# Routing the second expert layer in three parts instead of two

**Trace summary.** The page is one execution under the profiler, slowest core; times in us unless marked ns, Lnnn a source line. Parts: engine busy times, 40 slices in busy tenths (PEclk is TensorE's granted clock), DMA queues, the critical chain, the costliest instruction groups (busy, mean ns, idle before and its releaser), DMA issues.

```text
span 223.6 us, 3554 instructions
## 1 busy us (share of the span) xinstructions
PE 137.3 (61%) x1003; PEld 121.4 (54%) x1003; DVE 112.7 (50%) x550; ACT 72.7 (33%) x231; POOL 92.6 (41%) x113
## 2 busy tenths in 40 slices
PE   0001529999999910987779882000029999999910
PEld 0000319999999910355457661000019999999900
DVE  1898802343558410555687789980002564646510
ACT  2028003435353400244464736220003444343400
POOL 8140177777000005857701031577700346464560
PEclk9999999999999995699999998555556999999985
DMA  4999469698897990111100000127449999893000
GB/s 133 292 372 295 144 252 325 153 353 264 271 382 276 281 237 26 47 38 35 47 1 0 1 3 1 40 103 272 155 133 294 307 307 319 279 366 140 3 3 0
DMA packets 28131, 38.85 MB, mean 174 GB/s; under 512 B 3380, under 2 KB 21721, under 8 KB 28112
## 3 DMA queue, kind: packets, MB, share of 16 engines
q1 hardware_dynamic: 23248, 31.83, 43.0%
q0 software_dynamic: 2752, 5.74, 8.8%
q10 hardware_dynamic: 2112, 1.05, 1.6%
HBM read 12.06 MB, written 9.25 MB: 95 GB/s over the span
## 4 chain that ended last, share of the span: by engine, by line
PE 45%; DVE 20%; POOL 13%; DMA 8%; issue 7%; ACT 2%; SPq 2%; POOLq 1%; ACTq 0%; DVEq 0%
PE bank L575 20%; PE bank L586 18%; POOL sorted L368 5%; POOL rs L343 3%; POOL yin L357 3%; PE bank L557 3%; DVE norm L720 2%; DVE stats L714 2%; DMA rows<-in_L_attn_x 2%; DMA sorted<-ybuf 2%; DMA xin<-y,source 2%; DVE mv L727 2%; PE bank L546 1%; DMA sorted<-rows,pos 1%; ACT norm L476 1%
## 5 line engine op out<-in xcount | busy, mean ns | idle before, releaser
L377 POOL DMA_INDIRECT out<-ybuf,xin x23 | 22.6, 984 | 31.9 <-DVE ybuf L1013 28.2
L448 ACT ACTIVATE xt<-bank 128x128 f32<-128x128 f32 x46 | 13.1, 285 | 62.1 <-PE bank L557 62.0
L350 POOL DMA_INDIRECT xin<-y,source x23 | 22.3, 968 | 20.4 <-DVE source L929 13.7
L557 PE MATMUL bank<-ident,xin 128*128 128x128 f32 x46 | 13.9, 303 | 26.0 <-DMA xin<-sorted 20.5
L357 POOL DMA_INDIRECT yin<-sorted,pos x16 | 15.7, 979 | 33.3 <-DMA sorted<-ybuf 29.2
L997 DVE TENSOR_SCALAR hid<-bank,blocks 128x128 f32<-128x128 f32 x32 | 9.0, 343 | 33.8 <-PE bank L575 32.4
L343 POOL TENSOR_TENSOR rs<-var,minus_half 128x2 f32<-128x2 f32 (+3 forms) x10 | 11.6, 1159 | 30.6 <-DVE var L732 30.6
L575 PE MATMUL bank<-xt,blocks 128*128 128x128 f32 x128 | 21.7, 325 | 0.0
L557 PEld LDWEIGHTS bank<-ident,xin 128*128 128x128 f32 x46 | 7.1, 154 | 26.8 <-DMA xin<-sorted 20.8
L575 PEld LDWEIGHTS bank<-xt,blocks 128*128 128x128 f32 x128 | 20.2, 240 | 0.3 <-ACT xt L448 0.3
L425 ACT ACTIVATE rows<-rows,shift,rstd 128x128 f32<-128x128 f32 x32 | 12.6, 480 | 21.2 <-DVE shift L755 21.2
(11 more groups left out here) (168 smaller groups left out, 296.1 us busy)
## 6 DMA issues: line engine op xcount, KB each, us to landing
stage<-blocks SPq DMA_DIRECT2D x18, 578.0 KB, 4.3
spare<-blocks SPq DMA_DIRECT2D x12, 578.0 KB, 4.8
sorted<-empty_row SPq DMA_DIRECT2D x1, 2990.0 KB, 15.0
xin<-sorted SPq DMA_DIRECT2D x23, 130.0 KB, 3.3
blocks<-in_L_ffn_W SPq DMA_DIRECT2D x4, 512.0 KB, 8.0
blocks<-in_L_ffn_W SPq DMA_DIRECT2D x8, 256.0 KB, 8.2
sorted<-ybuf SPq DMA_DIRECT2D x23, 64.0 KB, 5.6
rows<-in_L_attn_x SPq DMA_DIRECT2D x4, 256.0 KB, 4.0
```

What stands on the lines that cost most here:

```text
L350: G.indirect_dma_start(xin[:, t % XIN, 0:D], None, y_d, bass.IndirectOffsetOnAxis(ap=source[:, t:t + 1].bitcast(U32), axis=0)).then_inc(xi ...
L377: G.indirect_dma_start(out_d.rearrange("b s d -> (b s) d"), bass.IndirectOffsetOnAxis(ap=xin[:, t % XIN, ID:ID + 1].bitcast(U32), axis=0), ...
L448: A.activation(xt[:, t % 3], xt_ps[t % 2], ACT.Copy).then_inc(s["xt_copied"], 1)
L557: T(xt_ps[t % 2], xin[:, t % XIN, 0:D], ident32[:]).then_inc(s["xt_done"], 1)
```

**Old kernel.**

| what | value |
|---|---|
| time, median of 3 runs | 225.47 us (224.8 to 226.66) |
| the profiled execution | 225.33 us, its span 223.6 us |
| PE, DVE, POOL busy | 61%, 50%, 41% of the span |
| chain that ended last, by engine | PE 45%, DVE 20%, POOL 13%, DMA 8%, issue 7% |
| second layer's first PE product | at 166.40 us of the span |
| a load of one extra tile's weights, 578 KB | 4.3 us from issue to landing (median of 18) |
| issues of the scatters, line 368 | 16, of 977 ns each |

**Computes.**

```python
x = x + 0.5 * ffn(layernorm(x))
x = x + attention(layernorm(x))      # linear attention with elu + 1, within a batch
x = x + 0.5 * ffn(layernorm(x))

def ffn(x):                          # E = 8 experts, hidden size 512
    expert = mod(floor(x @ wr + br), 8)
    y_e = relu(x @ W1[e] + b1[e]) @ W2[e] + b2[e]
    return y_e of the token's own expert
```

**Modification.** The second layer is routed in parts of 8, 6 and 2 tiles (batches 0 to 3, 4 to 6, 7). The first part's routing begins one turn earlier, and its steps are spread over turns 6 to 8 by a table of step counts. A new `route_next` serves the second and the third part; it keeps counts and bases for each part, and the third part adds the shift of tokens that fall in a tile added by the second. `te` is written by the last part. POOL does `root` for the second part after two scatters, and for the third after four. SP waits for one more routing signal before the first weights of the second layer.

```diff
-HT = 10
-PARTS = ((0, 0, TT), (1, 0, HT), (1, HT, TT))
+HT = 8
+PARTS = ((0, 0, TT), (1, 0, HT), (1, HT, TT - PER_BATCH), (1, TT - PER_BATCH, TT))
...
-            sp.wait_ge(routed, 4)
+            sp.wait_ge(routed, len(PARTS) + 1)
             for x in range(2):
                 weights(1, x)
...
             root(FIRST2)
+            dispatch(1, 0, 2)
             root(FIRST2 + 1)
-            dispatch(1, 0, 1)
+            dispatch(1, 2, 4)
             root(FIRST2 + 2)
-            dispatch(1, 1)
+            dispatch(1, 4)
             dispatch(2)
+            dispatch(3)
...
-            for b in range(HALF_BATCHES, B):
-                act.wait_ge(rstd_ready, FIRST2 + 2)
-                rows_normal(1, b)
+            for p, t0, t1 in ((p, t0, t1) for p, (f, t0, t1) in enumerate(PARTS) if p >= 2):
+                act.wait_ge(rstd_ready, FIRST2 + p)
+                for b in range(t0 // PER_BATCH, t1 // PER_BATCH):
+                    rows_normal(1, b)
...
-                if i == HALF_TURN + 2:
-                    rank_tokens(1)
...
+                if i == HALF_TURN + 1:
+                    rank_tokens(1)
             rank_tokens(2)
+            rank_tokens(3)
...
-            def second_bases():
-            def route_second(p):
+            def bases(q):
+            def route_next(p):
...
+                if p == 3:
+                    V.tensor_tensor(by_expert(older0, p), by_expert(rank, p), spread(newer_from[1][:], p), ALU.is_ge)
...
+                if p == 3:
+                    V.tensor_tensor(by_expert(older, p), by_expert(older0, p), spread(adj[2][:], p), ALU.mult)
...
+                if p == 3:
+                    V.tensor_tensor(slot1[:, 0:n], slot1[:, 0:n], older[:, 0:n], ALU.add)
...
+                if p == len(PARTS) - 1:
+                    V.tensor_scalar(te[:, f], te_sum[p][:], float(E - 1), None, ALU.min).then_inc(routed, 1)
...
+            def second_part_routing():
+                yield from inverse_root_levels(FIRST2 + 1)
+                dve.wait_ge(rstd_ready, FIRST2 + 2)
+                yield from route_experts(2)
+                yield from route_next(2)
+                yield from bases(2)
...
+            SLOTS = {HALF_TURN: (1, 1, 1, 2, 1), HALF_TURN + 1: (1, 1, 2, 2, 0), HALF_TURN + 2: (2, 3, 3, 3, 0),
+                     TURNS - 1: (4, 4, 0, 0, 0)}
...
+                    run(side)
+                    dve.wait_ge(x2_ready, B - 1)
+                    stats_of = signal(tile_stats(2, PER_BATCH * (d + 1), PER_BATCH))
+                    tile_dots(PER_BATCH * (d + 1), PER_BATCH)
                     dve.wait_ge(dve_step, stats_of)
+                    step(aggregate(2, HT, TT - PER_BATCH - HT))
                     add_eps(2, HT, TT - PER_BATCH - HT)
+                    raw_key(2)
+                    side = second_part_routing()
...
-            tile_dots(TT - 2 * PER_BATCH, 2 * PER_BATCH)
-            second_bases()
-            raw_key(2)
-            inverse_root(FIRST2 + 1, pieces=2)
-            dve.wait_ge(rstd_ready, FIRST2 + 2)
-            run(route_experts(2))
-            route_second(2)
+            dots_of = signal(tile_dots(TT - PER_BATCH, PER_BATCH))
+            run(side)
+            dve.wait_ge(dve_step, dots_of)
+            raw_key(3)
+            inverse_root(FIRST2 + 2)
+            dve.wait_ge(rstd_ready, FIRST2 + 3)
+            run(route_experts(3))
+            run(route_next(3))
             ffn(1)
```

More of the change, by code:

```diff
@@ L117, in build @@
             sb(n, [P, E * TT]) for n in ("beyond", "newer0", "newer", "slot0", "slot1", "slot2", "slot3"))
[L119 to L124, removed]
+        PER_PART = range(len(PARTS))
+        cnt, extra_end, past = ([sb(f"{n}{p}", shape) for p in PER_PART]
+                                for n, shape in (("cnt", [P, E]), ("extra_end", [P, E]), ("past", [P, NX, E])))
+        extra = [sb(f"extra{p}", [P, E], I32) for p in PER_PART]
+        start, end0, newer_from, adj, adj_base, te_sum, te_before = (
+            [sb(f"{n}{p}", [P, w]) for p in PER_PART]
+            for n, w in (("start", E), ("end0", E), ("newer_from", E), ("adj", E), ("adj_base", E), ("te_sum", NX), ("te_before", NX)))
+        cnti, cnt_new, rank_base0, rank_base, first_new, added_end, start0 = (
+            sb(n, [P, E], I32 if n == "cnti" else FP32)
+            for n in ("cnti", "cnt_new", "rank_base0", "rank_base", "first_new", "added_end", "start_diff"))
+        te_new = sb("te_new", [P, NX])
+        older0, older = sb("older0", [P, E * TT]), sb("older", [P, E * TT])
         posf, pos, pos1 = sb("posf", [P, TT]), sb("pos", [P, TT], I32), sb("pos1", [P, TT], I32)
@@ L129, in build @@
         source = sb("source", [P, NT], I32)
-        past, tef, te0, tef2 = sb("past", [P, NX, E]), sb("tef", [P, NX]), sb("te0", [P, NX]), sb("tef2", [P, NX])
         te = sb("te", [P, 2, NX], I32)
@@ L812, in route_first @@
                 V.tensor_copy(tot[:, 0:n], r_ps[:, 1, 0:n])
-                k = signal(V.tensor_reduce(cnt[:], by_expert(r_ps[:, 1], p), AX.X, ALU.add))
+                k = signal(V.tensor_reduce(cnt[p][:], by_expert(r_ps[:, 1], p), AX.X, ALU.add))
                 yield
@@ L816, in route_first @@
                 V.tensor_tensor(pre[:, 0:n], scan[:, 0:n], tot[:, 0:n], ALU.subtract)
-                k = signal(V.tensor_scalar(cnti[:], cnt[:], float(P), -1.0, ALU.max, ALU.add))
+                k = signal(V.tensor_scalar(cnti[:], cnt[p][:], float(P), -1.0, ALU.max, ALU.add))
                 yield
@@ L822, in route_first @@
                                 ALU.subtract)
-                k = signal(V.tensor_scalar(extra[:], cnti[:], 7, None, ALU.logical_shift_right))
+                k = signal(V.tensor_scalar(extra[p][:], cnti[:], 7, None, ALU.logical_shift_right))
                 yield
@@ L826, in route_first @@
                 V.tensor_tensor(rank[:, 0:n], rank[:, 0:n], r_ps[:, 0, 0:n], ALU.add)
-                k = signal(V.tensor_tensor_scan(extra_end[:], ones32[:, 0:E], extra[:], 0.0, ALU.mult, ALU.add))
+                k = signal(V.tensor_tensor_scan(extra_end[p][:], ones32[:, 0:E], extra[p][:], 0.0, ALU.mult, ALU.add))
                 yield
@@ L830, in route_first @@
                 V.tensor_tensor(by_expert(slot0, p), by_expert(rank, p), first_slot[:, :, 0:m], ALU.add)
-                V.tensor_tensor(past[:], extra_no[:], extra_end[:].rearrange("p (a e) -> p a e", a=1).to_broadcast([P, NX, E]),
+                V.tensor_tensor(past[p][:], extra_no[:], extra_end[p][:].rearrange("p (a e) -> p a e", a=1).to_broadcast([P, NX, E]),
                                 ALU.is_ge)
-                k = signal(V.tensor_tensor(adj0[:], extra_end[:], extra[:], ALU.subtract))
+                k = signal(V.tensor_tensor(start[p][:], extra_end[p][:], extra[p][:], ALU.subtract))
                 yield
                 dve.wait_ge(dve_step, k)
-                k = signal(V.scalar_tensor_tensor(adj[:], adj0[:], float(P), extra_base[:], ALU.mult, ALU.add))
+                k = signal(V.scalar_tensor_tensor(adj[p][:], start[p][:], float(P), extra_base[:], ALU.mult, ALU.add))
                 yield
                 dve.wait_ge(dve_step, k)
-                k = signal(V.scalar_tensor_tensor(by_expert(beyond, p), by_expert(rank, p), float(P), spread(adj[:], p),
+                k = signal(V.scalar_tensor_tensor(by_expert(beyond, p), by_expert(rank, p), float(P), spread(adj[p][:], p),
                                                   ALU.is_ge, ALU.mult))
@@ L842, in route_first @@
                 dve.wait_ge(dve_step, k)
-                V.tensor_reduce(tef[:], past[:], AX.X, ALU.add)
+                V.tensor_reduce(te_sum[p][:], past[p][:], AX.X, ALU.add)
                 k = signal(V.tensor_tensor(slot1[:, 0:n], slot0[:, 0:n], beyond[:, 0:n], ALU.add))
@@ L849, in route_first @@
                 if p == 0:
-                    V.tensor_scalar(te[:, f], tef[:], float(E - 1), None, ALU.min)
+                    V.tensor_scalar(te[:, f], te_sum[p][:], float(E - 1), None, ALU.min)
                 yield
@@ L857, in route_first @@
                 yield
-            def second_bases():
[L862 to L866, removed]
-            def route_second(p):
+            def bases(q):
+                V.tensor_scalar(newer_from[q][:], extra[q][:], float(P), float(P), ALU.mult, ALU.add)
+                V.scalar_tensor_tensor(te_before[q][:], past[q][:, :, E - 1], -float(E), te_sum[q][:], ALU.mult, ALU.add)
+                k = signal(V.tensor_scalar(end0[q][:], extra_end[q][:], -1.0, extra_end[q][:, E - 1:E], ALU.mult, ALU.add))
+                yield
+                dve.wait_ge(dve_step, k)
+                k = signal(V.tensor_tensor(start0[:], end0[q][:], start[q][:], ALU.subtract))
+                yield
+                dve.wait_ge(dve_step, k)
+                V.tensor_scalar(adj_base[q][:], start0[:], float(P), None, ALU.mult)
+                yield
+            def route_next(p):
                 f, t0, t1 = PARTS[p]
```

(114 more changed lines are left out.)

**Forecast.** POOL's scatters were taken to set the time: -1.9 + 1.4 + 0.3 + 0.5 = +0.3 us for the last scatter, plus 0.5 us for the weight loads. Forecast 226.3 us, 8 times in 10 between 223.5 and 228.3.

**After the run.** The kernel now needs 0.51% more time.

The kernel with three parts took 226.97 us (median of 20 runs, 225.0 to 228.04), the kernel before 225.55 us beside it (20 runs). The ratio is 1.0051, with a 95% interval of 1.0029 to 1.0073, so by this ratio the change makes the kernel slower by about 1.2 us, or half a percent. (The ratio is not the quotient of the two medians, which lie 1.4 us apart.)

A forecast was written before the change was run, and what follows sets the result against it.

The forecast's parts named there:

- What sets the time: Second layer's routing: POOL's scatters, about 1.27 us each, set the time, and whatever moves the last scatter moves the end.
- The early start: Routing eight tiles a turn earlier: first slots at 138.7 us, first scatter at 139.6 us, 1.9 us gained.
- The second root on POOL: A second root, of six columns, inside POOL's run of scatters costs some 1.4 us.
- The waits for DVE: POOL waits 0.3 us for the third part's variance, and its slots cost perhaps 0.5 us.
- The late expert numbers: Expert numbers at about 160.7 us instead of 150.95 put two weight loads beside the last scatters: +0.5 us.
- The sum: Last scatter: -1.9 + 1.4 + 0.3 + 0.5 = +0.3 us; the weight loads were priced at +0.5 us besides.
- The case for the other side: Turns absorb the added steps, first scatter at 138 us, POOL never waits for slots: 223.8 us; no chance of its own.

**Why the forecast held, and which of its terms did not.**

The forecast was 226.3 us, slightly slower, against 226.97 us measured beside 225.55 us. All times below are counted from one instruction ahead of everything that the change touches, the last four-column variance of the attention norm (the mark). The main cause is this: starting the scatters 2.95 us earlier is taken back by POOL, which needs 22.30 us instead of 19.90 us for the sixteen, and by the last scatter's landing, which takes 3.5 us instead of 2.4 to 2.7 us because the first two weight loads, issued 8.7 us later than before, run beside it.

Step by step:

- **What sets the time.** That the run of scatters on POOL sets the start of the second layer held: where an edit moved the last scatter, the first product moved with it. Moving batch 7 ahead of DVE's wait brought the last scatter 1.19 us and the first product 1.26 us earlier. That the end moves as the first product does held only within 1.3 us, as told below.
- **The early start.** It was put at 1.9 us and measured 2.95 us (from 21.73 to 18.78 us). The first part's variance came where it was forecast, 6.32 us from the mark (forecast: 126.1 us, which is 6.3 us from the mark of before). The routing steps between it and the slots were quicker than was feared: the slots came at 17.81 us instead of 18.9 us. The early start needs no third part: with the other eight tiles as one second part and batch 7 not held back, the scatters began at 18.76 us, and the kernel took 222.89 us against 224.65 us for the kernel before.
- **The second root on POOL.** It was put at 1.4 us and cost 1.27 us, as a step between scatters of 2.54 us instead of 1.27 us.
- **The waits for DVE.** They were put at 0.3 us for the variance and 0.5 us for the third part's slots, and measured 0.65 and 0.42 us. They came from the named cause: DVE stood 1.85 us before it added batch 7. With batch 7 moved ahead both waits were gone.
- **The late expert numbers.** This term was too small. It was put at 0.5 us and was 0.8 us between the two profiles, and 1.0 us where only the loads were moved: issuing them behind the first row reads took the landing from 3.54 to 2.50 us. Delaying only the loads in the kernel of two parts took the landing to 3.50 us and the time from 224.9 to 225.7 us. The cost is all in the landing; the first row read behind the loads stayed at 2.16 us. The Trainium skill, in "DMA: Bandwidth & Descriptors", section "Issuing engines are not separate DMA queues", says that transfers started by different engines run on the same 16 DMA engines and interleave. These traces agree: loads from SP's queue lengthened a scatter from POOL's by 0.8 to 1.0 us.
- **The sum.** From the mark to the first product it was forecast at +0.8 us and is +0.3 us between the two profiles (46.62 to 46.90 us): -2.95 us for the start, +2.40 us for the run of scatters, +0.82 us for the landing. The early start was 1 us better than put and the other terms together some 0.5 us worse.
- **The case for the other side.** It was that the first scatter goes out at 138 us and POOL never waits, which would make the kernel faster. Its first half came about, with a first scatter at 138.56 us on the clock of before; POOL did wait, 1.1 us in all.

That the time came within 0.7 us of the forecast is in part luck. Two errors of opposite sign met in the sum, and the measured loss, 1.2 us (0.7 to 1.6), and 0.8 us (0 to 1.5) when the kernel with three parts was timed a second time, is more than the stretch up to the first product shows.

The part of the time outside the span adds about 0.2 us: it is 1.83 to 2.13 us in six profiles with three parts, 1.71 to 1.82 us in four with two. What is left, about half a microsecond, stays open. Two stretches that the change doesn't touch differ by more than that from one execution to another. One is everything up to the mark, which comes 118.35 to 121.90 us from the start of the span. The other is the rest of the kernel behind the first product, which takes 56.46 to 57.78 us in the ten profiles and follows the granted clock of TensorE. PE has stood idle for 10.6 to 21.2 us when the first product begins, the granted clock is then 0.50 (1.2 GHz), and it stays so for another 3.7 to 6.6 us of products before it rises to 1.00 (2.4 GHz). The sooner it rose, the shorter the rest: 56.46 us where it rose 3.7 us behind the first product (the kernel before with its loads delayed), 56.70 us at 4.6 us (three parts), 57.20 us at 5.5 us (before), 57.78 us at 6.6 us (two parts of eight). Between the profiles before and after this is worth 0.5 us in favour of three parts, so there it hides loss and does not explain any.

The mean granted clock of an execution was at most 0.880 in 21 of 32 executions with three parts and in 9 of 64 of the kernel before; in the first comparison the 15 such executions with three parts took 227.1 us on average, the other five 225.6 us. The open half microsecond may lie there, but whether the lower clock is a cause or comes of a PE that waits longer was not tested. Moving the buffers of the first layer alone did not slow the kernel (ratio 0.9988, 0.9951 to 1.0025).

Of the kernels tried, two beat both versions: three parts with the row reads ahead of the weights and batch 7 ahead of DVE's wait (ratio 0.9948, 0.9922 to 0.9974), and the simpler two parts of eight tiles (ratio 0.9914, 0.9882 to 0.9946). Which of the two is faster is not shown, since their intervals overlap.

**What to carry to other kernels.**

When work is cut into more parts so that a serial issuer can start earlier, count what each part adds on that issuer and on the engine that prepares the parts; here 2.95 us at the start became 0.55 us at the last scatter. Look also at what waits for the last part alone. Here the expert numbers, which used to be ready 10.7 us ahead of the last scatter, came 1.4 us ahead of it, and the weight loads that they release met the critical landing. Try to move the boundary between the parts before adding one: two parts of eight tiles took 222.89 us against 224.65 us.

**What the runs showed of the hardware.**

- A scatter of 128 rows landed in 2.44 to 2.72 us in the five profiles with no weight loads beside it, and in 3.50 to 3.54 us in the four with two 578 KB loads beside it, whichever kernel it was.
- POOL issued scatters that had nothing to wait for at steps of 1.26 to 1.27 us, of which 0.96 us are busy. A scatter that waited on an idle POOL for its slots started 0.97 us after DVE began to write them (139.71 to 140.68 us).
- POOL's power is paid by the column: 0.73 us for 2 columns, 1.02 us for 4, 1.36 us for 6, 1.64 to 1.71 us for 8, 1.95 us for 10. Merging roots saves the fixed part, an estimate of roughly 0.4 us from the lengths at 2 and 10 columns.
- Two weight loads were issued by SP in 1.75 to 2.00 us, four in 5.18 us, and the row reads behind the four started 1.18 us later than behind two: a longer burst holds the issuing queue itself.
- Behind the first product of the second layer TensorE kept a granted clock of 0.50 for 3.7 to 6.6 us, and the rest of the kernel took 56.46 to 57.78 us, longer the later the clock rose to 1.00.
